# GpSimd begins to split the first mixture's weights when the batch norm's four images are scaled

### Which function is being tuned?

```python
x = x + _L0_conv_ref(_ln_c(x), ...)
t = _to_tokens(x)
t = t + _L0_ffn_ref(_ln_t(t), ...)
...
def _L0_conv_ref(x, ...):
    mean, var = x.mean(axis=(0, 2, 3)), x.var(axis=(0, 2, 3))
    xn = (x - mean) * rsqrt(var + EPS) * bn_gamma + bn_beta      # xr: xn as [n, c, s]
    k = softmax(wk @ xr + bk, axis=pixels)
    q = softmax(wq @ xr + bq, axis=channels of a head)
    v = wv @ xr + bv
    context = einsum('bnks,bnvs->bnkv', k, v)
    ...
def _L0_ffn_ref(x, gate_w, gate_b, w1, w2, w3):
    ...
    hidden = silu(x @ w1[e]) * (x @ w2[e])      # 16 experts
    return (hidden @ w3[e]) weighted by the two best gates
```

### What was edited?

GpSimd waits until all four images are scaled (`IMAGES` is 4) before it begins to split the weights. Nothing else changes: the operations, their sizes and their order on each engine are the same.

```diff
@@ -1063,6 +1063,7 @@
                 pool.tensor_tensor(q_quarter(r), q_quarter(r), spread(q_max[:, r * 8:(r + 1) * 8, :], 3, HK),
                                    ALU.mult).then_inc(s.q_soft, 1)
 
+            pool.wait_ge(k.bn.scaled, IMAGES)
             split_weights(k, pool)
             for r in range(4):
                 shift(r)
```

### What does the profiler show before the change?

The page is one execution under the profiler, slowest core; times in us unless marked ns, Lnnn a source line. Parts: engine busy times, 40 slices in busy tenths (PEclk is TensorE's granted clock), DMA queues, the critical chain, the costliest instruction groups (busy, mean ns, idle before and its releaser), DMA issues. The chain is left out here.

```text
span 1807.2 us, 32921 instructions
## 1 busy us (share of the span) xinstructions
PE 1678.7 (93%) x12503; PEld 955.4 (53%) x12503; DVE 1077.2 (60%) x1532; ACT 966.8 (53%) x1427; POOL 871.1 (48%) x730
## 2 busy tenths in 40 slices
PE   5879999999689999998999997999999769999998
PEld 3635555554244444444444445777777535555554
DVE  6667777766863332365334236666656467777766
ACT  2545555555236666526666645666666355555554
POOL 3318887877025333313333335333323008877777
PEclk8999999999799999998999998999999879999999
DMA  5004343333202222401222340000000004333333
GB/s 126 1 15 118 108 111 111 110 109 101 74 1 79 90 83 66 103 2 32 93 79 67 96 95 1 1 2 1 2 1 1 3 5 122 116 118 116 114 116 103
DMA packets 74948, 121.64 MB, mean 67 GB/s; under 512 B 18306, under 2 KB 22594, under 8 KB 74146
## 3 DMA queue, kind: packets, MB, share of 16 engines
q1 hardware_dynamic: 74786, 119.48, 22.7%
HBM read 115.74 MB, written 3.67 MB: 66 GB/s over the span
## 5 line engine op out<-in xcount | busy, mean ns | idle before, releaser
L766 POOL TENSOR_TENSOR x<-x,mx_gated 128x512 f32<-128x512 f32 x254 | 326.7, 1286 | 85.6 <-DVE mx_gated L718 83.4
L711 DVE TENSOR_TENSOR mx_hidden<-ps,mx_hidden 128x1024 f32<-128x1024 f32 (+1 forms) x256 | 246.2, 962 | 177.2 <-PE ps L579 176.7
L579 PE MATMUL ps<-tokens_high,w_high 64*128 64x512 f32 x1536 | 330.9, 427 | 8.7 <-ACT mx_hidden L873 5.0
L873 ACT ACTIVATE mx_hidden<-ps,w_bias 128x1024 f32<-128x1024 f32 x256 | 264.1, 1115 | 124.8 <-PE ps L579 124.8
L579 PE MATMUL ps<-tokens_high,w_low 64*128 64x512 f32 x1536 | 305.7, 393 | 0.0
L579 PE MATMUL ps<-tokens_low,w_high 64*128 64x512 f32 x1536 | 305.5, 393 | 0.0
L919 POOL TENSOR_TENSOR x<-x,mx_gated 128x512 f32<-128x512 f32 x126 | 161.5, 1282 | 253.3 <-DVE mx_gated L891 253.3
L891 DVE SCALAR_TENSOR_TENSOR mx_gated<-ps,w_bias,mx_gates 128x512 f32<-128x512 f32 x128 | 96.0, 750 | 280.1 <-PE ps L843 260.6
L694 ACT ACTIVATE mx_hidden<-ps 128x1024 f32<-128x1024 f32 x256 | 248.5, 1022 | 15.4 <-PE ps L579 1.4
L1884 DVE TENSOR_TENSOR c_near_weights<-c_near_hats 128x768 f32<-128x768 f32 x192 | 190.0, 1037 | 102.8 <-PE ps L1755 102.8
L648 PE MATMUL ps<-mx_hidden,w_second 128*64 128x512 f32 x1024 | 248.4, 605 | 0.4 <-DVE mx_hidden L711 0.4
(11 more groups left out here) (225 smaller groups left out, 1905.6 us busy)
## 6 DMA issues: line engine op xcount, KB each, us to landing
mx_gates<-gate_board SPq DMA_DIRECT2D x768, 128.0 KB, 3.1
w_first<-in_f_first SPq DMA_DIRECT2D x4, 1024.0 KB, 11.6
c_weight<-in_c_weight SPq DMA_DIRECT2D x1, 2304.0 KB
x<-in_x SPq DMA_DIRECT2D x8, 256.0 KB, 5.8
w_second<-in_f_second SPq DMA_DIRECT2D x4, 512.0 KB, 13.3
w_first<-in_f_first SPq DMA_DIRECT2D x4, 512.0 KB, 9.8
out_x<-x SPq DMA_DIRECT2D x16, 128.0 KB, 2.7
gate_board<-xn SPq DMA_DIRECT2D x56, 16.0 KB, 2.1
```

What stands on the lines that cost most here:

```text
L579: last = pe.matmul(out[h], weights[w][half(h), w_own], tokens[t][half(h), t_own], start=(p == 0), stop=(p == 2))
L711: dve.tensor_tensor(own, second[:, 0:halves, :], own, ALU.mult).then_inc(s.hidden.semaphore, 1)
L766: pool.tensor_tensor(place, place, gated[:, n % GATED, :], ALU.add).then_inc(s.added.semaphore, 1)
L873: act.activation(hidden[:, n % HIDDEN, f], first[:, (n * F + f) % BLOCKS], ACT.Gelu, bias=w.bias1[:, e * F + f:e * F + f + 1]).then_inc(s. ...
```

### How fast was the old version?

| what | value |
| --- | --- |
| median of 3 runs | 1807.97 us (1805.74 to 1810.24) |
| span of the profiled execution | 1807.2 us |
| TensorE matmul busy | 1678.7 us (93%) |
| VectorE busy | 1077.2 us (60%) |
| ScalarE busy | 966.8 us (53%) |
| GpSimd busy | 871.1 us (48%) |

### What was predicted before the run?

Between 32.9 and 49.6 us a chain from VectorE's batch norm and scaling to TensorE's keys and ScalarE's evictions was taken to bound the kernel. An earlier key start (2.6) and full clock (1.6) gave 4.2 us less: likeliest 1804.0 us, range 1801.0 to 1807.0.

### Did it help?

The edit hardly moved the run time (-0.36%).

| | before | after |
| --- | --- | --- |
| median | 1808.6 us (8 runs) | 1801.45 us (8 runs, 1797.8 to 1804.37) |
| ratio | | 0.9964, 95% interval 0.9952 to 0.9976 |
| span of the profiled execution | 1807.2 us | 1797.3 us |

The kernel became faster by 0.36%, 6.5 us with an interval of 4.3 to 8.7 us (the ratio times 1808.6). Two of the eight runs before took 2440.85 and 3347.35 us and are left out of the ratio; the median of the other six is 1807.49 us, 6.0 us above the median after. Each run of the changed kernel comes with a mean granted clock of TensorE, and that clock will matter: the eight runs after lie in two groups, 1797.8 to 1800.49 us at a clock of 0.973 to 0.976, and 1802.41 to 1804.37 us at 0.971.

A forecast was written before the change was run, and what follows sets the result against it.

The forecast's parts named there:

- 2.6 + 1.6 = 4.2 us: At the key products: 2.6 us from keys starting at 37.1 instead of 39.67, 1.6 us from keys at full clock.
- VectorE and GpSimd take turns: Between 32.9 and 49.6 us: a 1.75 us VectorE operation is one GpSimd operation of 1.26 plus about 0.49 its own.
- 0.49: Scaling of the images: about 0.49 us of VectorE's own time in each operation of 1.75 us.
- 37.8 forecast: Scaling with the split moved behind it: first image ready at about 36.0 us, the fourth at 37.8.
- the low clock in the keys: Clock rises before 37.1 us, is lost after the idle gap, is 0.52 mid-keys; without the gap it should stay 1.00.
- The 1.6 us of the sum: Key products at clock 1.00: eight chunks at 0.95 us each take 7.6 us instead of 9.2.
- the split would end at about 53 us: GpSimd splits from 37.8 to about 53 us; its first query shift, due at 53.0, loses at most some tenths.
- The rival: Seven key and query reductions and evictions take turns with the split, 1.26 us each: 8.8 less 4.2, ending at 1812.6 us.
- Most of it should reach the end: From the keys to the kernel's end: most of the 4.2 us arrives, as all behind it is one chain.
- the likeliest class: Whole kernel: within 0.3% had chance 0.69, faster by over 0.3% 0.25, slower by over 0.3% 0.06.

### Why was the prediction right, and where it was too small?

**The main cause: the keys start earlier and at full clock.** The prediction said that the path here runs from VectorE's scaling to TensorE's key products, and that moving GpSimd's split away lets the keys start as soon as the idle matmuls end. That is what happened: the keys started at 37.17 us instead of 39.67, the granted clock was 0.99 through them (0.52 in their middle before) and they took 7.71 us instead of 9.21, and the product behind them came at 44.72 us instead of 48.71. Forecast were 2.6 + 1.6 = 4.2 us, measured 4.0 us, and, counted from the first idle matmul, 4.1 to 4.5 us over two traces of before and three of after (15.20 and 15.36 us from the first idle matmul to that product, against 11.10, 11.05 and 10.91). With the changed kernel's keys held back by nine more passes of idle matmuls, and all else as changed, it took 1804.26 us instead of 1801.45: 2.8 us lost for 3.45 us of delay (4.0 us lost if each is taken against the kernel before of its own session). And it took as long as the kernel before with five more passes (1805.01 us, ratio 0.9986 in both), whose second product comes as late (14.37 us behind the first idle matmul, against 14.55) while VectorE and GpSimd still collide: only the keys' start and pace matter, within about 2 us.

**Why VectorE was slow.** The step said that VectorE and GpSimd take turns on these operations. Beside the subtractions a column operation took 1.19 us, without them 0.16; an image 1.75 us, without them 0.81. Not every operation waited: a reciprocal of one column, with one input, took its 0.16 us while the subtractions ran in the kernel before. In one trace, with only the subtractions delayed to the first scaled image, both lengths of an image stand side by side, and GpSimd's subtraction stretches too (11.26 us for eight instead of 9.90). The page "GPSIMD Engine Reference" of the Trainium skill, section "Specifications", says that GpSimd shares its SBUF interfaces with VectorE and that this contends with VectorE instructions in a two-port mode or with two SBUF inputs. The traces agree for two inputs: the column operation lost 1.03 us, and the reciprocal nothing. The one-input scaling lost 0.94 us; no row says in which mode it ran. Each loss is most of a GpSimd subtraction of 1.26 us, while the reductions of the keys ran at 1.22 us beside GpSimd and at 1.16 to 1.22 us without it. One size was off: an image alone takes 0.81 us, not 0.49; successive ones start 0.72 us apart, so all four took 2.98 us, and the last was ready at 38.33 us against 37.8 forecast. That cost nothing: the first was ready at 36.16 us, and TensorE was held by its idle matmuls until 37.17 anyway. Whether fewer idle matmuls would gain that last 1.0 us was not tried.

**What did not pay.** VectorE lost 6.3 us of busy time here (3.03 to 0.48 us in the columns, 6.74 to 2.98 us in the images) and only 4.0 us arrived. With the subtractions started at the first scaled image, the four images took 4.88 us and the kernel still 1803.73 us, ratio 0.9970 (0.9958 to 0.9981): no key waited for an image, so images two to four are ready in time at either length.

**The clock.** The step said that the low clock in the keys comes from TensorE's idle gap of 2.6 us ahead of them. With that gap filled in the kernel before by five more idle passes, and nothing else changed, the keys took 7.59 us instead of 9.21 while VectorE stayed slow; that is one trace. Of two traces of the kernel before, one shows the clock up in the gap and down again in the keys, the other shows it at 0.50 from the idle matmuls through the gap into the keys (9.33 us), so there it had never risen. The page "TensorE: Matmul & The Clock Gate" of the Trainium skill, section "What's actually happening", says that the slow state is the default and activity releases it, and that how many matmuls run cold varies between runs of the same kernel. The traces agree with both: the clock was low in the keys behind a gap, and without a gap it rose sometimes before the idle matmuls ended and sometimes in the keys. Their duration so was 7.59 to 7.71 us in three traces of the changed kernel, and 8.80 us where only the subtractions were delayed and the keys had the same start. The 1.6 us of the sum are therefore right in size for the traces of the changed kernel, but not sure in every execution.

**GpSimd's deadline.** The step said that the split would end at about 53 us, just when its first shift of the queries is due. It ended at 52.87 us and the shift began at 53.20, behind an idle 0.33 us that ended with VectorE's maximum. The rival, in which reductions and evictions take turns with the moved split and the kernel ends at 1812.6 us, did not happen: those operations kept their 1.22 us.

**The step that was too small.** "Most of it should reach the end" gave 1804.0 us; measured were 1801.45 us, inside the forecast range, and 6.5 us (4.3 to 8.7) of gain for 4.1 to 4.5 us at the keys. So the size from the keys to the end was off by about 2 us, of which the interval leaves little sure, and the likeliest class, within 0.3%, was not the one that came (0.36%, interval 0.24 to 0.48%). What the runs show in its place: time follows TensorE's mean clock, 1.05 us for each 0.001 over 61 runs. The changed kernel has 0.0018 more mean clock than the kernel before (0.9731 and 0.9713), worth about 1.9 us by that slope, and at equal clock it is 3.9 +- 1.2 us faster. That is no clean split into local gain and rest: between 0.0010 and 0.0019 of mean clock lies at the idle matmuls and the keys themselves (0.74 and 0.66 from 30 to 50 us before, 0.83 in two traces of after), and its price is already in the 4.1 to 4.5 us. A surplus is not the split's alone either: the kernel before with the gap filled has a higher clock too (0.9735), with a local gain of 0.8 us and 2.4 us in time (0.9 to 4.2), and the changed kernel with its keys held back keeps 3.1 us (0.7 to 4.5) with 0.65 us of local gain. Where the surplus of about 2 us comes from stays open. The dips near the changes of layer do not explain it: from 460 to 560 us the clock was 0.85 and 0.90 in two traces of before and 0.88 in three of after. The draw of the clock and the different sessions may both have their share in it.

### What carries over to other kernels?

When a small VectorE operation on SBUF takes several times its own length (here 1.19 us instead of 0.16), look for the GpSimd operation that runs across it: work of GpSimd that nobody awaits can stand behind the critical scalars, if its own deadline leaves room (here 0.1 to 0.3 us were left over three traces). Count such a gain at the engine that waits, not at the one that becomes faster: TensorE's idle matmuls set the floor here. And a gap on TensorE can cost twice, once as the gap (here 2.57 us) and once as a slow clock in the work behind it (here 1.5 us); take the second from the granted clock of the rows, in more than one trace.

### What did the runs show that was not expected?

- Where the trace shows VectorE waiting for GpSimd, the wait falls on each short operation with two SBUF inputs anew: three column operations of 0.16 us cost 3.03 us beside GpSimd, as much as four images without it (2.98 us). The reciprocal right ahead of them, with one input, did not wait (0.16 us).
- Runs of one kernel differ by 6.6 us (1797.8 to 1804.37 us), more than the whole local gain. Two traces of the changed kernel that agreed within 1.0 us up to 1438 us ended 3.2 us apart; behind 1438 us their windows differ in the clock from 1410 to 1510 us (0.88 and 0.85).
